# New step orders for all five instruction streams and new PSUM fill banks in a two-layer transformer kernel

### What does this kernel compute?

```python
x = layernorm(x + attn0(x, Wq, Wk, Wv, Wo))            # softmax, grouped heads
x = layernorm(x + down(silu(gate(x) * gs) * (up(x) * us)) * ds)   # weights cast to float8_e4m3fn
x = layernorm(x + attn1(x, wq, wk, wv, wo))
w = lut[idx]                                           # gate, up and down of layer one
x = layernorm(x + (silu(x @ w_gate.T) * (x @ w_up.T)) @ w_down.T)
```

### What does the change do?

The lists of steps of all five engines are written anew, and with them the FB tile of each fill step. No step is added or removed, and no instruction changes. At the start, the table decoding of chunk 0 now comes ahead of the first row maximum and ahead of the first fp8 chunk; the projections of jobs 2 and 3 come later. Below, the core of the diff: the beginning of each list and a middle part of TensorE's and of VectorE's.

```diff
     "PE": (
-        "q.0.0@0 q.0.1 kv.0.0@1 kv.0.1 kv.1.0@2 kv.1.1 q.1.0@0 q.1.1 max.0.0 q.2.0@1 q.2.1 max.0.1 q.3.0@0 q.3.1 "
-        "kv.2.0@2 max.0.2 kv.2.1 max.0.3 max.0.4 max.0.5 max.0.6 max.0.7 max.0.8 max.0.9 mt.0.0@1 max.0.10 max.0.11 "
...
-        "down.0.0@2 down.0.1 pv.1.3.2 score.1.15 max.2.7 gu.0.4.0@0 gu.0.4.1 down.0.2 pv.1.3.3 max.2.8 down.0.3 "
...
-        "gu.1.0.0@1 gu.1.0.1 pv.2.0.3 score.2.4 max.2.15 gu.1.1.0@2 gu.1.1.1 gu.1.2.0@0 tr.0.1@1 score.2.5 max.3.0 "
+        "q.0.0@2 q.0.1 kv.0.0@0 kv.0.1 q.1.0@2 q.1.1 kv.1.0@1 max.0.0 max.0.1 max.0.2 max.0.3 max.0.4 kv.1.1 max.0.5 "
+        "max.0.6 kv.2.0@1 kv.2.1 max.0.7 max.0.8 max.0.9 mt.0.0@0 q.2.0@2 q.2.1 max.0.10 score.0.0 max.0.11 score.0.1 "
...
+        "tr.1.0@1 max.2.15 score.2.5 pv.2.0.2 pv.2.0.3 pv.2.1.0 pv.2.1.1 max.3.0 score.2.6 mt.2.1@0 down.0.0@2 down.0.1 "
     "ACT": (
-        "q.0 q8.0 lutix.0 kv.0 qmid.0 kmid.0 lutix.1 q8.1 q.1 kv.1 qmid.1 q8.2 lutlow.0 kmid.1 lutix.2 q.2 q8.3 kv.2 "
+        "q.0 kv.0 qmid.0 kmid.0 lutix.0 lutix.1 q.1 lutlow.0 q8.0 q8.1 q8.2 kv.1 qmid.1 q8.3 lutix.2 lutlow.1 q8.4 "
...
     "DVE": (
-        "scales lutbits.0 q8.0 q8.1 lut2.0 max.0.0 lut3.0 lut4.0 max.0.1 lutbits.1 q8.2 max.0.2 max.0.3 max.0.4 q8.3 "
-        "max.0.5 lut2.1 max.0.6 q8.4 max.0.7 lut3.1 max.0.8 lut4.1 mt.0.0 max.0.9 lutbits.2 max.0.10 q8.5 max.0.11 "
-        "max.0.12 q8.6 max.0.13 lut2.2 max.0.14 lut3.2 max.0.15 lut4.2 mt.0.1 lutbits.3 max.1.0 q8.7 max.1.1 max.1.2 "
-        "max.1.3 q8.8 max.1.4 lut2.3 max.1.5 q8.9 max.1.6 turn.0.0 max.1.7 lut3.3 max.1.8 mt.1.0 q8.10 max.1.9 lut4.3 "
+        "lutbits.0 scales lut2.0 lut3.0 lut4.0 max.0.0 lutbits.1 max.0.1 q8.0 max.0.2 max.0.3 max.0.4 q8.1 max.0.5 "
+        "lut2.1 q8.2 max.0.6 lut3.1 max.0.7 lut4.1 q8.3 mt.0.0 max.0.8 q8.4 max.0.9 lutbits.2 max.0.10 q8.5 max.0.11 "
+        "max.0.12 max.0.13 q8.6 lut2.2 lut3.2 lut4.2 max.0.14 max.0.15 q8.7 max.1.0 mt.0.1 lutbits.3 max.1.1 max.1.2 "
+        "max.1.3 max.1.4 lut2.3 lut3.3 lut4.3 lutbits.4 max.1.5 q8.8 max.1.6 max.1.7 mt.1.0 q8.9 max.1.8 max.1.9 "
...
     "POOL": (
-        "qdif.0 kdif.0 q.0 kv.0 lut1.0.0 q8w.0 lut1.0.1 lut1.0.2 lut1.0.3 qdif.1 q8w.1 q.1 kdif.1 lutlow.0 kv.1 "
+        "qdif.0 kdif.0 q.0 kv.0 lut1.0.0 lut1.0.1 lut1.0.2 lut1.0.3 qdif.1 lutlow.0 q8w.0 lut1.1.0 lut1.1.1 lut1.1.2 "
...
     "SP": (
-        "ldxt.1 load.0 ldq8.0 ldq8.1 ldix.0 ldix.1 ldix.2 qstack.0.0 kstack.0.0 qstack.0.1 ldq8.2 qstack.0.2 "
-        "kstack.0.1 kstack.0.2 ldxt.2 ldq8.3 load.1 ldxt.3 ldx.0 kstack.1.0 qstack.1.0 qstack.1.1 ldix.3 qstack.1.2 "
+        "ldxt.1 load.0 ldq8.0 ldq8.1 ldix.0 ldix.1 ldxt.2 ldxt.3 kstack.0.0 qstack.0.1 kstack.0.1 qstack.0.2 kstack.0.2 "
+        "qstack.0.0 qstack.1.0 ldq8.2 ldix.2 load.1 lutlow.0 ldq8.3 ldq8.4 qstack.1.1 qstack.1.2 ldq8.5 ldix.3 ldix.4 "
...
```

### Where does the old version spend its time?

How to read it: one execution, slowest core, us unless ns; L and a number is a source line. 1 busy time by engine, 2 the same in 40 slices (tenths; PEclk the granted TensorE clock), 3 DMA queues, 4 the chain that set the end, 5 groups by cost and what they waited for, 6 DMA issues and landing times.

```text
span 357.0 us, 7099 instructions
## 1 busy us (share of the span) xinstructions
PE 298.9 (84%) x2608; PEld 197.6 (55%) x2608; DVE 267.7 (75%) x405; ACT 224.6 (63%) x408; POOL 222.9 (62%) x297
## 2 busy tenths in 40 slices
PE   8546237768868786997999999999999999999993
PEld 7433002223324562572454774687677987879993
DVE  7959998899796999899997896657754667414363
ACT  2652656888775744866766776688577636554440
POOL 4697859530958657997659946265465525627862
PEclk9958555999999998999999999999999999999999
DMA  6368562201411100023000311723003100000000
GB/s 191 100 205 201 158 193 71 74 24 43 135 59 31 50 4 2 27 66 96 4 4 23 93 45 50 229 55 80 1 4 91 44 3 31 3 2 30 2 29 31
DMA packets 24889, 23.07 MB, mean 65 GB/s; under 512 B 3558, under 2 KB 24854, under 8 KB 24854
## 3 DMA queue, kind: packets, MB, share of 16 engines
q1 hardware_dynamic: 24854, 22.61, 22.2%
HBM read 10.47 MB, written 3.26 MB: 38 GB/s over the span
## 4 chain that ended last, share of the span: by engine, by line
PE 55%; DVE 16%; POOL 9%; ACT 6%; issue 6%; SPq 5%; DMA 2%; POOLq 0%; ACTq 0%; DVEq 0%
PE FB L1262 14%; PE PV L1205 9%; PE FB L1287 7%; DVE LV L1068 6%; PE MM L1150 5%; DVE MX L958 5%; PE SC L1184 4%; PE FB L1234 4%; POOL LV L742 4%; ACT PB L858 3%; PE SC L1179 3%; PE FB L1217 2%; SPq L546 2%; POOL LO L731 2%; PE FB L1243 2%
## 5 line engine op out<-in xcount | busy, mean ns | idle before, releaser
L958 DVE TENSOR_REDUCE MX<-MM 128x4 f32<-128x1024 f32 x96 | 117.1, 1220 | 34.9 <-PE MM L1150 34.1
L858 ACT ACTIVATE PB<-SC 128x1024 f32<-128x1024 f32 x96 | 98.2, 1023 | 32.3 <-PE SC L1179 20.8
L1150 PE MATMUL MM<-KS,QS 62*128 62x256 bf16 (+1 forms) x384 | 47.6, 293 | 35.4 <-DVE MX L958 27.3
L1205 PE MATMUL PV<-PB,VP 128*32 128x256 f32 x768 | 60.4, 400 | 2.9 <-ACT PB L858 2.6
L724 POOL TENSOR_TENSOR HL<-HF,HH 128x256 fp32r<-128x256 f32 (+1 forms) x48 | 37.1, 777 | 32.2 <-ACT HH L835 32.1
L742 POOL TENSOR_SCALAR LV<-LB,LD,LT 128x432 f32<-128x432 uint8 x80 | 56.3, 716 | 0.9 <-DVE LB L1054 0.6
L1150 PEld LDWEIGHTS MM<-KS,QS 62*128 62x128 bf16 (+1 forms) x384 | 19.1, 97 | 62.6 <-DVE MX L958 41.9
L1068 DVE COPY_PREDICATED LV<-LB,LV 128x1728 f32<-128x1728 uint8 (+2 forms) x30 | 45.9, 1531 | 3.0 <-POOL LV L742 2.8
L1262 PE MATMUL FB<-XH,W 128*128 128x256 f32 x192 | 43.5, 308 | 1.5 <-DVE HF L1029 1.0
L1262 PE MATMUL FB<-XL,W 128*128 128x256 f32 x192 | 38.5, 282 | 0.0
L1026 DVE SCALAR_TENSOR_TENSOR AA<-TH,FB 128x256 f32<-128x256 f32 (+1 forms) x48 | 19.9, 414 | 22.4 <-ACT TH L849 17.9
(11 more groups left out here) (107 smaller groups left out, 570.5 us busy)
## 6 DMA issues: line engine op xcount, KB each, us to landing
QS<-QP SPq DMA_DIRECT2D x48, 128.0 KB, 2.4
IX<-in_idx SPq DMA_DIRECT2D x10, 216.0 KB, 2.8
dw<-LO SPq DMA_DIRECT2D x10, 216.0 KB, 2.2
W1L<-dw SPq DMA_DIRECT2D x10, 216.0 KB, 3.6
KS<-KP SPq DMA_DIRECT2D x24, 64.0 KB, 2.0
XT<-in_xt SPq DMA_DIRECT2D x4, 256.0 KB, 3.1
X<-in_x SPq DMA_DIRECT2D x4, 256.0 KB, 4.1
RAW<-in_gate SPq DMA_DIRECT2D x4, 192.0 KB, 2.8
```

Source lines behind the costliest of these rows:

```text
L858: act.activation(PB[:, quad % PB_QUADS, kt, :, :], SC[:, :, :], ACT.Exp, scale=DH[layer(j)] ** -0.5).then_inc(exp_done, 1)
L958: dve.tensor_reduce(mx, MM[:, :, :].rearrange("p (f i) s -> p f i s", f=2), axis=AX.X, op=ALU.max).then_inc(max_red, 1)
L1150: ins = pe.matmul(MM[:, 2 * f + i, :], QS[lo:lo + r, j % NST, qs + h, qt * P:(qt + 1) * P], keys(j)[lo:lo + r, j % NST, ks, :], start=True ...
L1205: ins = pe.matmul(PV[32 * c:32 * c + 32, r % 2, :], v, PB[:, quad % PB_QUADS, kt, place(j, c), :], start=part == 0, stop=part == (3, 1)[la ...
```

### How long did it take before?

| | us |
|---|---|
| median of 3 runs | 358.99 |
| lowest, highest | 357.65, 359.09 |
| profiled execution, its span | 357.0 |
| TensorE matmul busy (PE) | 298.9 (84%) |
| VectorE busy (DVE) | 267.7 (75%) |
| ScalarE busy (ACT) | 224.6 (63%) |
| GpSimd busy (POOL) | 222.9 (62%) |

### What was predicted before the run?

VectorE was taken to bound the kernel up to about 180 us, TensorE later. The terms 3.5 - 3 + 1.5 gave about 2 us, with shorter stalls at full buffers 3 us: 356 us, range 348 to 364 us.

### Faster or slower?

Faster: a run takes 1.7% less time than it did.

| | before | after |
|---|---|---|
| median, us | 359.04 (4 runs) | 352.61 (4 runs) |
| lowest, highest, us | 357.65, 360.22 | 351.39, 353.50 |
| span of the profiled execution, us | 357.0 | 350.2 |
| mean granted clock of TensorE in it | 0.94 | 0.90 |

The ratio of the runs is 0.983, 95% interval 0.9801 to 0.9859; by the medians it is 6.4 us less. Ratios use fast executions alone: one of the old kernel beside the last two experiments, of 1489.2 us, counts in none. The same lines carry numbers smaller by 3 in the new kernel, so L1202 is the old L1205. First the stretches of the new kernel (length, busy us and count of PE, PEld, DVE, ACT, POOL, granted clock, DMA share, GB/s), which answer to the earlier trace rows.

What follows compares the result with a forecast made beforehand.

Steps and rivals of the forecast that it cites:

- the prediction's first: After about 180 us: TensorE is busy 30.0 of 30 us; no order can shorten that part, only start it sooner.
- The lead at the start: First to ninth maximum, 24.0 us: 3 to 4 us back, as projections of jobs 2 and 3 move out.
- the two decoding copies between the first two maxima: At the start on VectorE: two copies of 2.26 us no longer stand between the first two maxima.
- More maxima with nothing between them: Mid-list on VectorE, up to job 5: about 20 pairs against 12; 8 more at 0.36 us give back some 3 us.
- The idle time of VectorE between 30 and 180 us: Before the saturation: 2.4 us of VectorE idle in each early stretch, perhaps 10 us in all to be had.
- TensorE with 1.5 us more of its work done when it becomes the limit: At the first maximum of job 5: about 1.5 us more TensorE work done, which counts in the saturated part.
- The way to the other side: Feed-forward steps of jobs 0 and 1 move later, some 7 us; 363 us if half is not won back; slower 0.32.

Runs made afterwards that it cites:

- the last two experiments: After 195 us alone: old kernel with 11 pv steps put off to their partners, 356.92 us; new kernel with 19 pv steps pulled ahead, 359.18 us.

### Why was the prediction wrong?

The kernel went from 359.0 to 352.6 us; 356 us was predicted, so the direction and the range held, but the gain is 6.4 us where 3 us was forecast, more than double. **The main cause of the gain is that the new order makes the late part of the kernel, in which TensorE hardly idles (waits of 0.4 us after 195 us in the old kernel, 0.8 us in the new), cheaper: 4.3 us by the two traces, of which the greater part comes from keeping the pv matmuls together.**

The step that failed is the prediction's first, which put this term at nothing: that where TensorE is busy 30.0 of 30 us "no order can shorten that part; it can only start it sooner". With the old order kept until 195 us and only what follows taken from the new lists, the kernel took 355.1 us, 4.0 us less. With the new order until 195 us and the old one after, it took 358.6 us, no gain. What the order decides there is how often TensorE changes between the pv matmuls, which use 32 columns of weights, and the others. After 195 us the old order has 29 separate runs of pv steps (unbroken successions of them), the new one 13. Joining 11 pv steps to their partners in the old kernel after 195 us (19 runs) brought 1.4 us by the medians, 1.8 us by the ratio; pulling 19 pv steps out of their runs in the new kernel, each one or two places ahead, brought it back to the time before. The 277 steps that the old kernel began after 195 us, the late steps, cost 156.2 us in the old kernel (29 runs), 154.3 us with the pairs joined (19), 151.9 us in the new kernel (13) and 158.2 us with the pv steps pulled ahead (32), of which 0.8 us are more waits. So a run costs 0.19 us (1.9 us for 10 fewer) to 0.29 us (5.5 us for 19 more). At that, 16 fewer runs are 3.0 to 4.6 us, and 4.3 us was measured; by the two traces 3.7 of them are in the pv steps and the steps directly ahead of one. What else in the late order helps or harms is not parted by an experiment. This cost was in the old trace, in the spacing of starts: a pv step alone occupies TensorE for 0.57 us, one of a row of four 0.47 us, and the step ahead of a run is longer by some 0.1 us. TensorE's busy share and its waits do not show it.

The other terms, one by one:

- The lead at the start, 3 to 4 us from the first to what the prediction called the ninth maximum. It was the tenth: nine maxima, 11.0 us of work, lay in those 24.0 us. The stretch shrank to 22.8 us and began 1.4 us earlier, 2.6 us together, but later maxima were up to 10.9 us behind the old kernel's, in job 2, and ahead again by 0.7 us at the second maximum of job 3. The term was sized from a place that does not set the end. Of what was said to bring it, the two decoding copies between the first two maxima take 2.26 us together, not each.
- More maxima with nothing between them, 3 us given back through VectorE's idle time, priced at 34.9 us over 96 maxima, 0.36 us each. Only 9.6 of the 34.9 us lay before 180 us, 0.16 us for each of the 59 maxima there, so the price was that of the late part. Yet the idle time before 180 us grew by 9.2 us (9.6 to 18.8), three times the term, while VectorE's busy time there fell by 9.8 us (160.0 to 150.2; in the whole kernel by 13.5 us), which the prediction held constant. The two nearly cancel. The idle time of VectorE between 30 and 180 us was 13.0 us and not some 10, as from 90 to 120 us it was busy only 25.0 of 30 us.
- TensorE with 1.5 us more of its work done when it becomes the limit. In the profile of the new kernel the late steps start 2.5 us earlier than in the old one. In the three other kernels that share its early order it was 0.7 us (old order after 195 us), 1.1 us (pv runs broken up by later steps) and 4.4 us (pv steps pulled ahead). The sign was right, the size varies from execution to execution.
- The way to the other side, 7 us of TensorE work leaving the early stretch. Work did leave it: 176 matmuls instead of 248 from 60 to 90 us. It was won back from 120 to 180 us (590 instead of 487), where the old order had left TensorE idle 8.7 of 60 us and the new one 3.5 us.

What stays open: how much of the early gain comes from fewer clashes of VectorE with GpSimd, and how much from the work held back until 120 us. No run parted them. The late half brought 4.0 of the 6.4 us by the medians. The remaining 2.4 us are not shown for the early half by itself: with the new order until 195 us and the old one after, which pays 1.4 us where the orders meet, the kernel came out level with the old one (358.6 against 359.1 us).

### What carries over to other kernels?

Where an engine is full, ask what each step costs next to its neighbours: take the time from start to start of a step alone and of the same step in a row, and count how often the order changes between kinds. Group such steps only where TensorE is the limit; with the same pairing made in the whole list, the kernel took 360.8 us against 359.1 (interval of the ratio 0.9996 to 1.0065), as the late steps, 1.8 us cheaper, began 3.7 us later in its profile. When an order is rewritten as a whole, swap it half by half: the two mixed kernels told in one go which half holds the gain.

### What did the runs show of the hardware?

- What a step costs TensorE depends on its neighbours. At full clock a pv step (8 matmul records with 32 columns of weights) takes 0.57 us from start to start when alone; in a run of four, 1.86 us long, the first takes 0.46, the inner ones 0.43 and the last 0.55 us. A max step takes 0.44 to 0.45 us ahead of most steps and 0.53 us ahead of pv. Another change of kind only moves time: after 195 us a layer-one score step takes 0.25 us ahead of a gate or up step instead of 0.44 us, but the gate or up step behind it 0.90 instead of 0.71 us.
- One and the same VectorE instruction can take ten times as long while GpSimd works beside it. In the old kernel a 128x96 tensor_scalar took 2.03 us at 14.56 us, beside three GpSimd instructions, and 0.20 us at 38.28 us, where GpSimd did nothing:

```profile
14.13 1.03 POOL L655 TENSOR_TENSOR KP<-KR,KP 64x256 bf16<-64x256 f32 x1
14.56 2.03 DVE L1042 TENSOR_SCALAR BIG<-AA 128x96 int32<-128x96 int32 x1
15.15 1.37 POOL L742 TENSOR_SCALAR LV<-LB,LD,LT 128x432 f32<-128x432 uint8 x2
...
17.30 0.51 POOL L680 TENSOR_SCALAR W<-TH 128x384 fp32r<-128x384 f32 x1 [0.78 <-DVE TH L1046]
17.68 0.21 DVE L1042 TENSOR_SCALAR BIG<-AA 128x96 int32<-128x96 int32 x1 [0.46 <-ACT AA L883]
...
38.28 0.20 DVE L1042 TENSOR_SCALAR BIG<-AA 128x96 int32<-128x96 int32 x1
```

  Not every overlap costs: at 17.68 us it took 0.21 us beside a GpSimd instruction. Over the kernel its mean fell from 535 to 295 ns, and that of the decoding copies from 1531 to 1323 ns, with nothing changed but the order. The Trainium skill, page "SBUF — State Buffer", section "Who interferes with whom", states that VectorE in a two-port mode and GpSimd share ports and that the later one blocks until the first is done. The trace agrees with it in part: the slow instruction began 0.43 us after a GpSimd instruction, but it ended at 16.59 us, not when that one did at 15.16 us but after the two that began later had ended at 16.52 us. In which mode it ran, no row shows.
- The early order that leaves TensorE with less to do is granted less clock: 0.90 to 0.91 on the mean in the four runs of the new kernel, 0.92 to 0.94 in those of the old. Between 60 and 120 us the granted clock was 0.73 and 0.87 of full speed (2.4 GHz; the lower level is 1.2 GHz), in the old kernel 0.96 and 1.00. In the new kernel with pv steps pulled ahead after 195 us, the executions at 0.911 and 0.912 took 356.4 and 355.8 us, the three at 0.899 took 358.8 to 359.6 us, but the four at 0.905 took 357.6 to 360.4 us. So a share of the early lead seems to be paid in clock, differently each time; the mean clock alone does not order the times.
